# Cross-attention and mixture-of-experts kernel: the divided values are made on GpSimd, one head pair ahead, behind a semaphore of their own

**Profiler page.** The page is one execution under the profiler, slowest core; times in us unless marked ns, Lnnn a source line. Parts: engine busy times, 40 slices in busy tenths (PEclk is TensorE's granted clock), DMA queues, the critical chain, the costliest instruction groups (busy, mean ns, idle before and its releaser), DMA issues.

```text
span 1022.3 us, 32779 instructions
## 1 busy us (share of the span) xinstructions
PE 931.8 (91%) x13118; PEld 659.5 (65%) x13118; DVE 903.2 (88%) x1666; ACT 808.3 (79%) x1279; POOL 166.3 (16%) x163
## 2 busy tenths in 40 slices
PE   3888999999899999989999999989778988999995
PEld 2466567677566767656676766656566666777773
DVE  6899999999999999999999999899978988666663
ACT  5888888888889898888989888878777686666662
POOL 3020000002200004230000402003002334322322
PEclk9999999999999999999999999999979999999998
DMA  8700000160000027000002400001494273232221
GB/s 277 195 2 2 2 3 2 56 179 23 3 2 2 2 87 191 23 1 2 2 2 78 139 23 2 2 2 45 158 329 136 39 208 71 44 49 48 45 44 22
DMA packets 51458, 64.96 MB, mean 64 GB/s; under 512 B 3392, under 2 KB 47312, under 8 KB 51184
## 3 DMA queue, kind: packets, MB, share of 16 engines
q1 hardware_dynamic: 43648, 53.07, 17.0%
q0 software_dynamic: 7232, 9.60, 5.7%
q10 hardware_dynamic: 432, 0.19, 0.1%
HBM read 33.80 MB, written 29.05 MB: 61 GB/s over the span
## 4 chain that ended last, share of the span: by engine, by line
DVE 51%; PE 27%; ACT 9%; issue 6%; DMA 4%; POOL 1%; DVEq 0%; POOLq 0%; ACTq 0%; SPq 0%
DVE space L905 19%; DVE space L900 9%; DVE w L840 7%; ACT space L730 4%; PE ps L306 4%; PE ps L1362 3%; DMA out<-xf 3%; PE ps L298 3%; PE ps L300 2%; PE ps L299 2%; PE ps L1320 2%; PE ps L308 2%; PE ps L1425 2%; DVE space L913 2%; PE ps L1326 1%
## 5 line engine op out<-in xcount | busy, mean ns | idle before, releaser
L730 ACT ACTIVATE space<-space 128x1024 f16<-128x1024 f32 x256 | 267.9, 1056 | 73.2 <-DVE space L900 72.6
L905 DVE SCALAR_TENSOR_TENSOR space<-space 128x1024 f16<-128x1024 f16 x256 | 311.5, 1219 | 12.6 <-ACT space L730 11.9
L723 ACT ACTIVATE space<-ps 128x1024 f32<-128x1024 f32 x256 | 247.7, 1023 | 20.1 <-PE ps L1362 19.6
L1379 PE MATMUL ps<-w,space 128*128 128x65 f16 x2048 | 202.2, 195 | 5.5 <-DVE space L905 5.3
L1381 PE MATMUL ps<-w,space 128*128 128x64 f16 x2048 | 202.3, 193 | 0.0
L1383 PE MATMUL ps<-spare,space 128*128 128x65 f16 x2048 | 201.8, 194 | 0.0
L1379 PEld LDWEIGHTS ps<-w,space 128*128 128x128 f16 x2048 | 188.0, 98 | 13.2 <-DVE space L905 6.1
L1381 PEld LDWEIGHTS ps<-w,space 128*128 128x128 f16 x2048 | 187.5, 99 | 4.6
L1362 PE MATMUL ps<-w 64*128 64x512 f16 x1536 | 189.9, 380 | 0.5 <-ACT space L723 0.5
L1383 PEld LDWEIGHTS ps<-spare,space 128*128 128x128 f16 x2048 | 187.6, 98 | 0.0
L900 DVE TENSOR_SCALAR space<-space 128x1024 f32<-128x1024 f32 x256 | 166.2, 687 | 5.8 <-ACT space L723 5.1
(11 more groups left out here) (214 smaller groups left out, 1479.8 us busy)
## 6 DMA issues: line engine op xcount, KB each, us to landing
rows_by_expert<-blank SPq DMA_DIRECT2D x32, 530.0 KB, 11.2
w_even<-in_L_ffn_fc_w SPq DMA_DIRECT2D x12, 512.0 KB, 5.5
w_odd<-in_L_ffn_fc_w SPq DMA_DIRECT2D x12, 512.0 KB, 5.5
xf<-rows_by_expert SPq DMA_DIRECT2D x39, 132.5 KB
w_even<-in_ctx SPq DMA_DIRECT2D x4, 1024.0 KB, 6.1
space<-in_L_ffn_fc_w SPq DMA_DIRECT2D x8, 512.0 KB, 8.0
x<-in_x SPq DMA_DIRECT2D x4, 512.0 KB, 6.9
space<-in_L_xattn_Wkv SPq DMA_DIRECT2D x2, 1024.0 KB, 14.5
```

The costliest lines, as they stand in the source:

```text
L723: act.activation(expo[:, u % E_RING], ps[:, bank:bank + 2, :].rearrange("p a b -> p (a b)"), ACT.Exp, scale=DH ** -0.5, bias=math.log(LO_S ...
L730: act.activation(p_hi[:, u % P_RING], expo[:, u % E_RING], ACT.Copy, scale=1 / LO_SCALE).then_inc(hi_done, 1)
L905: dve.scalar_tensor_tensor(out=p_lo[:, u % P_RING], in0=p_hi[:, u % P_RING], scalar=-LO_SCALE, in1=expo[:, u % E_RING], op0=ALU.mult, op1= ...
L1379: pe.matmul(o_ps(h, n, OW), p_hi[:, slot, w], vals[:, parity, st, h, 0:OW], start=st == 0 and n == 0, stop=False, skip_group_check=True)
```

**Starting point.**

| what | before |
|---|---|
| median of 3 runs | 1022.61 us (1021.94 to 1022.79) |
| the profiled execution | 1024.05 us, its span 1022.3 us |
| PE busy | 931.8 us (91%) |
| DVE busy | 903.2 us (88%) |
| ACT busy | 808.3 us (79%) |
| POOL busy | 166.3 us (16%) |
| mean granted TensorE clock | 0.982 |

**Computes.**

```python
def attention(latents, context):                       # x: 4 x 512 x 256, ctx: 4 x 1024 x 256
    q = heads(layernorm(latents) @ Wq)                 # 16 heads of 64
    k, v = split(layernorm(context) @ Wkv)
    attn = clip(einsum('bhnd,bhsd->bhns', q, k) * 64 ** -0.5, -11, 11)
    return merge(softmax(attn) @ v) @ Wo + bo
x = x + attention(layernorm(x), ctx_1024)
x = x + sum over the two chosen experts e of
        comb[e] * (gelu(layernorm_e(x) @ fc1_w[e] + fc1_b[e]) @ fc2_w[e] + fc2_b[e])
```

**Change tried.** VectorE made `vals_s` of a chunk just before it made `vals_lo` of the same chunk, and one semaphore (`proj_split`) told TensorE of both. Now GpSimd makes `vals_s`, in two instructions per pair, each after ScalarE has written the rounded values of its chunk (`proj_hi`), and counts a new semaphore `vals_scaled`, on which TensorE waits ahead of units 0 and 4 of a pair. In GpSimd's list these instructions are set between the roots and the scatters of the batches, one pair ahead of the values' use. The arithmetic is the same.

```diff
--- before.py
+++ after.py
@@ -427,7 +427,7 @@
     ctx_stats_done, ctx_moments, ctx_root_done = sem("ctx_stats_done"), sem("ctx_moments"), sem("ctx_root_done")
     lat_normed, ctx_normed = sem("lat_normed"), sem("ctx_normed")
     turned, affine_done, hi_copied, split_done = sem("turned"), sem("affine_done"), sem("hi_copied"), sem("split_done")
-    proj_ready, proj_hi, proj_split = sem("proj_ready"), sem("proj_hi"), sem("proj_split")
+    proj_ready, proj_hi, proj_split, vals_scaled = sem("proj_ready"), sem("proj_hi"), sem("proj_split"), sem("vals_scaled")
     scores_ready, exp_done, clip_done, hi_done, lo_done = (
         sem("scores_ready"), sem("exp_done"), sem("clip_done"), sem("hi_done"), sem("lo_done"))
     pv_done, o_rec_done, attn_done = sem("pv_done"), sem("o_rec_done"), sem("attn_done")
@@ -649,18 +649,28 @@
             pool.indirect_dma_start(T["rows"], bass.IndirectOffsetOnAxis(ap=place_u[:, b, c, t:t + 1], axis=0),
                                     xf[:, b * NT + t, :], None).then_inc(sorted_rows, 16)
 
+        def scaled_values(pair):
+            for half in range(2):
+                pool.wait_ge(proj_hi, pair * CHUNKS + 4 + half)
+                v, v_s = (a[:, pair % 2, half * 4:half * 4 + 4, :, 0:DH].rearrange("p t h d -> p (t h) d") for a in (vals, vals_s))
+                pool.tensor_scalar(v_s, v, 1 / LO_SCALE, None, ALU.mult).then_inc(vals_scaled, 1)
+
         latents_root(0)
         context_root(0)
+        scaled_values(0)
         for b in range(B):
-            if b < LAST:
-                latents_root(b + 1)
-            if b > 0:
-                gate_root(b - 1)
-            if b < LAST:
-                context_root(b + 1)
-            if b > 0:
-                for i in range(2 * NT):
-                    scatter(b - 1, i // 2, i % 2)
+            for m in range(KI):
+                if m == 0 and b < LAST:
+                    latents_root(b + 1)
+                if m == 2 and b < LAST:
+                    context_root(b + 1)
+                if b * KI + m + 1 < PAIRS:
+                    scaled_values(b * KI + m + 1)
+                if m == 1 and b > 0:
+                    gate_root(b - 1)
+                if b > 0 and m == step("rows", b)[0]:
+                    for i in range(2 * NT):
+                        scatter(b - 1, i // 2, i % 2)
         pool.wait_ge(acc_cleared, 16)
         pool.wait_ge(acc_set, LAST * 16)
         for t in range(TILES):
@@ -889,9 +899,7 @@
                 lo_of(keys_lo[:, parity, t], src, keys_hi[:, parity, t], 1 / W_SCALE).then_inc(proj_split, 1)
             else:
                 t = slice((c - 3) * 4, (c - 2) * 4)
-                v, v_s, v_lo = (a[:, parity, t, :, 0:DH].rearrange("p t h d -> p (t h) d")
-                                for a in (vals, vals_s, vals_lo))
-                dve.tensor_scalar(v_s, v, 1 / LO_SCALE, None, ALU.mult)
+                v, v_lo = (a[:, parity, t, :, 0:DH].rearrange("p t h d -> p (t h) d") for a in (vals, vals_lo))
                 lo_of(v_lo, src.rearrange("p (t d) -> p t d", d=DH), v, 1 / W_SCALE).then_inc(proj_split, 1)
 
         def clip(u):
@@ -1366,6 +1374,8 @@
         def values(u):
             pair, st = divmod(u, UNITS)
             parity, slot = pair % 2, u % P_RING
+            if st % 4 == 0:
+                pe.wait_ge(vals_scaled, 2 * pair + st // 4 + 1)
             if st == 0:
                 pe.wait_ge(proj_split, pair * CHUNKS + 4)
                 if pair > 0:
```

**Effect.** Change in run time: +0.3%.

The changed kernel takes 1026.7 us (median of 20 runs, 1022.63 to 1029.88) against 1022.77 us (20 runs) before: the ratio is 1.003, 95% interval 1.0021 to 1.0038. That is 3.9 us slower, where 3 us faster was forecast.

What follows compares the result with a forecast made beforehand. The prediction took VectorE's in-order list, with TensorE a close second limit, to bound the attention stage. Its sum was -7 us (removal) + 4 us (hold-up) = -3 us, about 1019.5 us, range 1009 to 1031 us.

Steps and rivals of the forecast that it cites:

- the removal: Attention stage: taking 64 instructions of 283 ns from VectorE saves 6 to 7 us, entered in the sum as -7.
- the hold-up between GpSimd and VectorE: Attention stage: GpSimd instructions falling between two two-input VectorE instructions give back time; half of 32 cases at 0.25 us, 4 us.
- about half of the 12.8 us on the chain of waits: VectorE's 64 instructions count 0.20 us each, at most 12.8 us; nearly full TensorE lets half through, 6 to 7 us.
- A GpSimd instruction of 512 elements: GpSimd's new instruction: 0.2 + 0.38, about 0.6 us, estimated from 0.20 us at 4 elements and 0.294 us at 128.
- the new wait costs nothing: TensorE's wait for GpSimd's values: the result is needed only microseconds later, after the next pair's first scores, so no cost.
- The strongest case for a slower kernel: GpSimd's instruction takes about 1 us or more, stopping VectorE 0.35 us each; about 1031 us; slower by over 0.2%: 0.33.

**Why the prediction was wrong.**

Measured, the change made the kernel 3.9 us slower, 1022.77 to 1026.7 us, ratio 1.003 (1.0021 to 1.0038). The main cause is three waits of TensorE, 7.9 us together, for values that GpSimd makes behind another task in its list. With only the order of that task and the first half of the values exchanged, the kernel took 1019.01 us, 7.7 us less; with nothing but the three waits added to the kernel before, it took 1030.86 us, 8.0 us more.

Without the waits the forecast would have looked right, 3.8 us faster against 3, but in part by luck: the removal brought about 2 us more than the forecast's sum had it (9.2 against 7), and the hold-up between GpSimd and VectorE took about 1.4 us more (5.4 against 4).

Point by point:

- *VectorE and TensorE are both nearly full, and about half of the 12.8 us on the chain of waits comes through.* That VectorE's list sets the pace was right, the size too cautious. With 60 of the 64 divisions left out and nothing in their place, the kernel took 1013.64 us: 9.2 us come through, not 6 to 7. That TensorE takes the rest is not shown.
- *A GpSimd instruction of 512 elements takes about 0.6 us.* Wrong by a factor of 2.5 to 3: 1.49 us at the least, 1.88 us in the mean. The estimate drew a line from instructions of 4 and 128 elements to 512, from another operation and another type.
- *GpSimd and VectorE hold each other up, 4 us.* The size was near, though it was worked out from a GpSimd instruction of a third of the length. Between the removal alone (1013.64 us) and the removal with GpSimd's work but without the waits (1019.01 us) lie 5.4 us, give or take nearly 3 by the intervals of the two runs. VectorE's clip, 689 ns in the mean with the removal alone, takes 705 ns there: 256 x 16 ns is 4.1 us of the 5.4. What the rest is was not settled.
- *TensorE needs the result only after the next pair's first scores, microseconds later, so the new wait costs nothing.* This is the step that failed. It compared the moment when the rounded values are there with the moment when the product needs them, and left out what GpSimd's own in-order list puts between the two. In 29 of 32 pairs TensorE never waits for the values. For pairs 1, 9 and 17 GpSimd first waits for the next batch's statistics and makes its roots. At pair 9 the statistics came at 229.76 us, the roots took to 236.56 us, the first half of the values to 238.03 us, and TensorE had stood ready since 235.83 us. Even at 0.6 us for an instruction, TensorE would by an estimate have waited there for 1.3 us (236.56 + 0.6 - 235.83). The diff shows this order, and the time of the roots could be read in the trace before: nine instructions, 7.1 us from 408.18 to 415.24 us (lines below).
- *The strongest case for a slower kernel* was GpSimd stopping VectorE for 0.35 us at each of the 64 instructions, 22 us. That hold-up took 5.4 us in all; what made the kernel slower was a wait at three places.

The first and the last of the nine instructions of the roots in the kernel before (start us, us):

```profile
408.18 0.55 POOL L621 TENSOR_TENSOR x_part<-x_mean_var,eps 128x4 f32<-128x4 f32 x1 [3.63 <-DVE x_mean_var L850]
...
414.72 0.52 POOL L633 TENSOR_TENSOR x_shift<-x_part,x_twice 128x4 f32<-128x4 f32 x1
```

The parts, as differences between kernels that stand next to each other: -9.2 us (removal) + 5.4 us (GpSimd's work beside VectorE) + 7.7 us (the three waits) = +3.9 us. The sum comes out by construction and proves nothing; of the three, only the waits were measured a second time, at 8.0 us.

That a wait of 2.2 to 3.1 us costs a pair 2.9 to 3.5 us agrees with the granted clock: behind the wait at pair 9 it stood at 0.68 and 0.50 (1.2 GHz in place of 2.4) in two windows of 2 us, and the scores of two units took 2.35 us there, 1.47 us in the kernel before. With only the three waits added to the kernel before, the clock stayed at 1.00 behind the wait of pair 9, the scores took 1.47 us, and 2.7 us of waiting cost the pair 2.24 us. So the wait costs time by itself, and the clock adds to it where it falls. Over the 20 runs of the changed kernel the time goes with the mean granted clock: 1022.63 to 1024.94 us in the seven at 0.979 or more, 1025.45 to 1029.88 us in the thirteen at 0.977 or less, the profiled one among them.

**What to carry to other kernels.**

Work that is moved to a mostly idle engine becomes a part of that engine's in-order list: ask for each place what stands ahead of it, what that waits for and how long it takes, not only whether the engine is idle on average. Read the places one by one, at the seams between batches above all, because three places out of 32 decided the sign here. Comparing one event per pair in two traces shows at once whether a difference is a slope (a cost everywhere) or a few steps (a wait).

**What the hardware showed.**

GpSimd's float16 instruction on 128x512 elements took 1.49 us at the least and up to 2.82 us, where VectorE took 0.28 us. VectorE's one-input instructions (the division and the clip) were lengthened in some of the places where they met GpSimd's, by about 0.4 us where it is seen clearly (0.28 to 0.70 us for a division), and not in all: one division took its 0.28 us wholly within a GpSimd instruction of 2.35 us. VectorE's two-input line for the rest of the exponentials stayed at 1.21 to 1.27 us in the changed kernel. The Trainium skill (SBUF — State Buffer, "SBUF: two separate sides") says that GpSimd and those VectorE instructions that run in a two-port mode, or have two SBUF inputs while GpSimd reads SBUF, share a port pair as an exclusive lock, held for the whole instruction of the one that starts first. No run here shows in which mode the division ran. The trace agrees that they hold each other up, but not on the whole instruction: a division of VectorE that started 0.29 us into a GpSimd instruction of 1.72 us ended 0.70 us later, with 0.73 us of GpSimd's still to go. Spans on GpSimd are rough, so these are single readings, not a rule.
